# Keeping the last four tiles' FFN activations in SBUF instead of spilling them

### What is the reference?

```python
# x: (16, 2048, 1024); 16 query heads, 4 KV heads, window 512
x = x + layernorm(attention(layernorm(x), Wq, Wkv, Wproj))
h = relu(layernorm(x) @ w1 + b1)          # 1024 -> 4096
x = x + layernorm(h @ w2 + b2)            # 4096 -> 1024
```

### What was edited?

The outputs of the last 32 groups (the last four tiles) are written by ScalarE straight into `hb0`, without the wait for a staging tile's store, and are neither spilled nor loaded. The second FFN takes these four tiles first and then the others in order; it waits for the last activation before it begins. The loads of the other seven blocks of four tiles go into the two places by turns, beginning with the half of `w1`.

```diff
+F_KEPT = NF - 32
+ORDER = list(range(NTILES - 4, NTILES)) + list(range(NTILES - 4))
...
-                if i >= F_LAG:
+                if F_LAG <= i < F_LAG + NTILES - 4:
                     spill_h(2 * (i - F_LAG))
...
-                e.dma_start(out=x1r[j % 3], in_=x1_d[j]).then_inc(S[f"d_x1{j % 3}"], 16)
+                e.dma_start(out=x1r[j % 3], in_=x1_d[ORDER[j]]).then_inc(S[f"d_x1{j % 3}"], 16)
...
-                e.dma_start(out=y_d[j], in_=z[j % 2]).then_inc(S[f"d_o{j % 2}"], 16)
+                e.dma_start(out=y_d[ORDER[j]], in_=z[j % 2]).then_inc(S[f"d_o{j % 2}"], 16)
...
-            def load_h(b):
-                sup_done = 16 * (4 * (b + 1))
+            def load_h(q):
+                sup = q - 1
+                sup_done = 16 * (4 * (sup + 1))
                 e.wait_ge(S["d_h0"], sup_done)
                 e.wait_ge(S["d_h1"], sup_done)
-                if b == 1:
+                if q == 1:
                     e.wait_ge(S["p_f"], NF)
-                if b >= 2:
-                    e.wait_ge(S["p_ff"], 8 * (b - 1))
-                e.dma_start(out=hb[b % 2], in_=h_d[b]).then_inc(S[f"d_hb{b % 2}"], 16)
-
-            for b in range(NSUPER):
-                load_h(b)
+                else:
+                    e.wait_ge(S["p_ff"], 8 * (q - 1))
+                e.dma_start(out=hb[q % 2], in_=h_d[sup]).then_inc(S[f"d_hb{q % 2}"], 16)
+
+            for q in range(1, NSUPER):
+                load_h(q)
...
-                e.wait_ge(S[f"d_hb{b % 2}"], 16 * (b // 2 + 1))
+                if j == 0:
+                    e.wait_ge(S["a_f"], NF)
+                if b >= 1:
+                    e.wait_ge(S[f"d_hb{b % 2}"], 16 * ((b + 1) // 2))
...
-                if f % 4 == 0 and b >= 2:
+                if f % 4 == 0 and 2 <= b < F_KEPT // 4:
                     e.wait_ge(S[f"d_h{b % 2}"], 16 * (b // 2))
-                e.activation(hst[b % 2][:, (f % 4) * 512:(f % 4) * 512 + 512], f_bank(f)[:, :], AF.Relu,
-                             bias=b1f[:, m:m + 1]).then_inc(S["a_f"], 1)
+                dst = hst[b % 2][:, (f % 4) * 512:(f % 4) * 512 + 512] if f < F_KEPT else hb0[:, m * 512:m * 512 + 512]
+                e.activation(dst, f_bank(f)[:, :], AF.Relu, bias=b1f[:, m:m + 1]).then_inc(S["a_f"], 1)
```

### What does the profiler show before the change?

The page is one execution under the profiler, slowest core; times in us unless marked ns, Lnnn a source line. Parts: engine busy times, 40 slices in busy tenths (PEclk is TensorE's granted clock), DMA queues, the critical chain, the costliest instruction groups (busy, mean ns, idle before and its releaser), DMA issues.

```text
span 1656.6 us, 23040 instructions; the slowest of 8 cores (1650.1 to 1656.6 us)
## 1 busy us (share of the span) xinstructions
PE 1500.2 (91%) x7328; PEld 642.8 (39%) x7328; DVE 814.2 (49%) x1522; ACT 683.2 (41%) x1145; POOL 128.7 (8%) x132
## 2 busy tenths in 40 slices
PE   2567789999999988999999999997999999999998
PEld 0222234444444433344444444333444444444443
DVE  2566666556666655556665566531023333333333
ACT  1334556666666644566666666652300000000000
POOL 2011101010110101110010101100000000000000
PEclk8678889999999999999999999999999999999999
DMA  9942112214343352212122121247165245424421
GB/s 186 173 101 77 39 51 90 90 64 111 106 127 103 93 125 76 103 65 77 64 88 91 64 77 64 82 160 267 64 223 177 98 156 179 177 97 158 176 78 47
DMA packets 36788, 184.06 MB, mean 111 GB/s; under 512 B 4112, under 2 KB 4128, under 8 KB 33216
## 3 DMA queue, kind: packets, MB, share of 16 engines
q1 hardware_dynamic: 32400, 117.98, 19.9%
q0 software_dynamic: 4272, 64.60, 15.6%
HBM read 138.00 MB, written 75.50 MB: 129 GB/s over the span
## 4 chain that ended last, share of the span: by engine, by line
PE 82%; ACT 5%; DVE 4%; issue 3%; DMA 3%; ACTq 2%; DVEq 1%; POOL 1%; POOLq 0%; SPq 0%
PE FB L454 24%; PE YS L511 13%; PE SS L511 13%; PE DQ L373 7%; PE YS L417 5%; PE DK L363 4%; PE DK L431 4%; PE SS L396 4%; PE DQ L431 3%; ACT sb_hst L563 3%; PE DQ L454 2%; ACT sb_E L546 2%; DMA sb_wq<-wq 2%; ACTq L521 1%; PE FB L440 1%
## 5 line engine op out<-in xcount | busy, mean ns | idle before, releaser
L454 PE MATMUL FB<-sb_ln3T,sb_w 128*128 128x512 bf16 x1856 | 441.6, 381 | 19.6 <-ACT sb_hst L563 17.1
L546 ACT ACTIVATE sb_E<-SS 128x1024 bf16<-128x1024 f32 x280 | 286.2, 1022 | 112.0 <-PE SS L396 102.0
L454 PEld LDWEIGHTS FB<-sb_ln3T,sb_w 128*128 128x128 bf16 x1856 | 175.6, 98 | 237.5 <-issue 39.8
L563 ACT ACTIVATE sb_hst<-FB,sb_b1f 128x512 bf16<-128x512 f32 x232 | 159.4, 687 | 258.7 <-PE FB L454 248.6
L520 ACT ACTIVATE sb_st<-sb_st,sb_epsc 128x1 f32<-128x1 f32 x128 | 37.0, 289 | 444.3 <-DVE sb_st L790 425.6
L417 PE MATMUL YS<-sb_E,sb_VR 128*128 128x512 bf16 x560 | 159.2, 385 | 5.3 <-DVE sb_yT L695 5.1
L373 PE MATMUL DQ<-sb_wq,sb_lnT 128*128 128x512 bf16 x512 | 124.9, 388 | 8.2 <-DMA sb_wq<-wq 8.2
L396 PE MATMUL SS<-sb_qT,sb_KT 64*128 64x512 bf16 x560 | 112.6, 398 | 19.0 <-ACT sb_E L546 19.0
L785 DVE TENSOR_TENSOR sb_w<-SS,sb_w 128x512 f32<-128x512 f32 x32 | 22.1, 691 | 203.2 <-PE SS L511 114.4
L643 DVE TENSOR_REDUCE sb_st<-sb_sq 128x8 f32<-128x512 bf16 (+1 forms) x96 | 57.0, 593 | 114.0 <-ACT sb_sq L533 114.0
L511 PE MATMUL SS<-sb_w,sb_hb 128*128 128x512 bf16 x512 | 111.8, 379 | 0.0
(11 more groups left out here) (78 smaller groups left out, 1465.4 us busy)
## 6 DMA issues: line engine op xcount, KB each, us to landing
hs<-sb_hst SPq DMA_DIRECT2D x64, 512.0 KB, 3.0
sb_xa<-x SPq DMA_DIRECT2D x32, 512.0 KB, 4.7
sb_xr<-x SPq DMA_DIRECT2D x32, 512.0 KB, 5.4
x1s<-sb_xr SPq DMA_DIRECT2D x32, 512.0 KB, 3.7
sb_hb<-hs POOLq DMA_DIRECT2D x4, 4096.0 KB, 17.4
sb_w<-hs POOLq DMA_DIRECT2D x4, 4096.0 KB, 17.0
sb_w<-x1s SPq DMA_DIRECT2D x32, 512.0 KB, 4.1
y<-sb_w SPq DMA_DIRECT2D x32, 512.0 KB, 2.9
```

Of the source, the lines that this page charges most:

```text
L454: ins = e.matmul(f_bank(f)[:, :], w1[:, off:off + 128], ln3T[sup % 2][:, c * 512:(c + 1) * 512], start=(c == 0), stop=(c == 7))
L546: e.activation(E[n % 4][:, :], SS[:, :], AF.Exp, scale=0.125).then_inc(S["a_exp"], 1)
L563: e.activation(hst[b % 2][:, (f % 4) * 512:(f % 4) * 512 + 512], f_bank(f)[:, :], AF.Relu, bias=b1f[:, m:m + 1]).then_inc(S["a_f"], 1)
```

### What were the times without the change?

| | |
|---|---|
| time, median of 3 | 1660.67 us |
| the profiled execution | 1658.14 us |
| its span, slowest core | 1656.6 us |
| spans of the 8 cores | 1650.1 to 1656.6 us |
| TensorE busy | 1500.2 us, 91% of the span |
| ScalarE busy | 683.2 us, 41% |
| VectorE busy | 814.2 us, 49% |
| share of the chain that ended last | PE 82%, ACT 5%, DVE 4%, DMA 3% |
| spills `hs<-sb_hst` | 64 of 512 KB, 3.0 us to landing (median) |
| loads from `hs` | 8 of 4096 KB, about 17 us to landing (median) |

### What was expected?

The prediction took TensorE alone to set the time after attention, with two store-wait stalls before the second FFN. Saving 10 us less 0.9 for a new wait gave about 9 us: 1651.5 us, range 1647 to 1656.5.

### Did it help?

The edit saved 0.62% of the run time.

The changed kernel took 1649.99 us (median of 4 runs, 1649.35 to 1650.58) against 1660.37 us before (median of 3 runs, 1659.64 to 1660.67): a ratio of 0.9938, 95% interval 0.9919 to 0.9958, so about 10.4 us less. The profiled execution took 1649.94 us, with a span of 1648.4 us on its slowest core. (The execution of before that was profiled took 1658.14 us, some 2.2 us less than its kernel's median, so the two traces lie 8.2 us apart and not 10.4.)

What follows compares the result with a forecast made beforehand.

Steps and rivals of the forecast that it cites:

- The way and the mechanism: Just before the second FFN, groups from f = 224 go to the SBUF tile, wait for no store; saves about 10 us.
- The price of the stalls: First FFN matmul, f = 224 to 255: 65.3 us against 55.4 for 32 groups at 1.73; the missing 10 us is two stalls.
- The new wait: At the second FFN's start, its first matmul needs the last activation: 0.9 us added, once.
- Why the stores were slow: Spills at f = 224 and 228 are slow because w2 loads and the first 4 MB h load share the DMA engines.
- The second FFN gains nothing: Second FFN, 13.81 us per half tile without gap: operands were there in time, TensorE has no idle time to give back.
- the sum: Stretch before the second FFN: 10 us saved less 0.9 for the added wait, about 9 us.
- the 55 us that it gave each later load to hide under: In the second FFN, the later loads keep 55 us of matmuls to hide under.
- The feared loss of clock: Second FFN, 442 us: TensorE without rests granted 2% less clock, costing 9 us and leaving 1660; no separate chance given.

### Why was the prediction right?

**The forecast: about 9 us less, 1651.5 us; measured 1649.99, 10.4 us less than before.** The way and the mechanism were right, and the time lies inside the range of 1647 to 1656.5.

**Main cause.** Before, ScalarE could not write the outputs of the groups f = 224 and f = 228 until spill stores had freed its two staging tiles; it waited 10.1 us for them on the profiled core (some 1 us of each wait it spends between any two groups), and TensorE, which needs ScalarE to empty its PSUM banks, stood still for 6.5 us and then ran its next groups at a lower granted clock (0.50 for the first group, where 1.00 is full speed). The change lets these outputs go to a tile that nothing has to free. That it is the wait, and not the 8 MB of traffic that also went away, is shown by the kernel before with three idle tiles as extra staging places and all transfers kept: 1648.94 us against 1659.68, the whole gain, though its stores there took 15.3 us (median) to land.

**The price of the stalls** was worked out as 65.3 us for 32 groups, less 32 times 1.73: 10 us. It held. Listed one by one on the profiled core: TensorE idle for 2.79 and 3.66 us, and slow groups behind each stall. After the first, one group took 3.54 us, 1.81 more than 1.73; after the second, two took 2.40 and 2.90 us, 1.84 more than two at 1.73. Together that is 10.1 us. In the changed kernel the 32 groups and the new wait take 56.3 us.

**The new wait** for the last activation was put at 0.9 us, and the changed kernel shows 0.91 from the end of the last group to the second FFN's first matmul. The first tile of the second FFN also takes 13.97 us instead of 13.81. The kernel with the extra staging places, which has neither, is 1.05 us faster by the medians (1648.94 against 1649.99); with the two intervals as wide as they are, this agrees with the trace but doesn't prove it.

**Why the stores were slow** was said in one breath: the w2 loads and the 4 MB load of h share the DMA engines. The runs part the two. With the waits kept and the load and the last spills away, the kernel took 1653.36 us: 3.4 us above the changed kernel, which is what the w2 loads alone cost, by holding the first of the two stores for 11.9 to 13.8 us. The second wait goes away with the 4 MB load, as does some 2 us of the first, and the rest of the gain, some 7 us (1659.68 less 1653.36, and about 1 for the new wait that this kernel also has), hangs on it.

**The second FFN gains nothing** from one load less, as said: 442.2 us against 442.0. The prediction called 13.81 us of it half a tile; it is a whole tile of 128 tokens (32 of them make the 442 us). No term of the sum changes by that: the 55 us that it gave each later load to hide under are four such tiles, and no wait for a load shows after.

**The feared loss of clock there did not come.** The prediction's strongest way to no gain was that TensorE, without its rests, would be granted 2% less clock in the second FFN. The granted clock from 1210 to 1640 is 1.00 before and after, so in these runs the stalls had been no rest that the clock needed.

**What was short** is the size: 9 us forecast, 10.4 measured by the medians. The stretch itself gave 9.2 us in the traces, which is the sum as forecast. The remaining 1.2 us is no mechanism that a trace shows: the kernel before ranged from 1658.15 to 1660.67 us, more than that difference. The sum also rests on one core of one execution, the slowest, and it was right to take that one: on the others ScalarE's waits for stores were shorter, down to 5.7 us, and TensorE's idle time was 3.9 to 6.2 us instead of 6.5.

### What carries over to other kernels?

When an engine that empties PSUM waits for a store, ask what else is in the DMA queues at that moment: the store may be fast in the median (3.0 us over the 64 spills here) and five times slower in the one place where bulk loads are issued. More staging places there, or data that needs no staging, give the time back; here the time came back whether or not the traffic itself was removed (1649.99 us without it, 1648.94 with all of it). The price is read on the slowest core, as the wait may differ by core (5.7 to 10.1 us here). Two waits within 20 us of a 1,660 us program don't show in busy shares (TensorE 91% before and after); the waits of the engine in that window show them.

### What did the runs show of the hardware?

A small store beside a bulk load waits long. A 512 KB spill took 2.6 us alone. Spill 54, the store that f = 224 waited for, was issued while the w2 loads (4 MB) ran. Over the eight cores it took 13.8 to 16.6 us in the kernel before, and 11.9 to 13.8 us where the wait was put back and no load of h came behind the w2 loads. Spill 55, issued some 10 us later, took 14.1 to 17.5 us and 3.7 to 5.5 us. The queue rows for 1125 to 1170 (packets, MB, share of 16 engines), first of the kernel before, then of the kernel with the wait put back and that load away:

```profile
q0 software_dynamic: 432, 8.39, 55.6%
q1 hardware_dynamic: 720, 2.62, 14.3%
```

```profile
q0 software_dynamic: 288, 4.19, 31.0%
q1 hardware_dynamic: 435, 1.57, 8.6%
```

Queue 0 is GpSimd's, with w2 (4.19 MB in 288 packets, 14.5 KB each) and the load of h (the difference: 4.20 MB in 144 packets, 29 KB each); queue 1 is SyncE's, with spills of 3.6 KB a packet.

The Trainium skill, "DMA: Bandwidth & Descriptors", section "Queues, rings and completion order", says that each DMA engine goes round the queues that have work for it, one whole packet at a time. If its packets are the profile's, a spill would get by estimate 3.6 / (3.6 + 14.5) = 20% of the bytes beside w2 and 3.6 / (3.6 + 29) = 11% beside the load of h. The trace of the kernel before agrees once a spill moves. These are its queue rows for 1139 to 1145, where spill 54 goes beside w2, and for 1147 to 1157, where spill 55 (and from 1153.75 spill 56 behind it) goes beside the load of h:

```profile
q0 software_dynamic: 106, 1.74, 93.4%
q1 hardware_dynamic: 106, 0.39, 15.9%
```

```profile
q0 software_dynamic: 100, 3.28, 89.8%
q1 hardware_dynamic: 98, 0.40, 9.7%
```

The two queues move nearly as many packets each (106 and 106, then 100 and 98), and the spill gets 0.39 of 2.13 MB, 18%, and then 0.40 of 3.68 MB, 11%. From issue to landing the spills have less than that, for two reasons that the trace shows. Of spill 54, issued at 1132.90, no packet moved between 1133 and 1137, while queue 0 moved 89; why isn't known. And spill 55, issued at 1142.25, came while spill 54 was still under way in the same queue until 1146.7.

A stall can cost TensorE more than its idle time. The slices of the kernel before around the first stall (us; busy time and count of PE, PEld, DVE, ACT, POOL; granted clock, DMA share, GB/s):

```profile
1142.00:1146.00 4.00, 2.84 (x14) 1.08 (x11) 0.00 (x0) 0.17 (x1) 0.00 (x0) 1.00 1.05 357
1146.00:1150.00 4.00, 2.37 (x6) 0.87 (x7) 0.00 (x0) 1.27 (x2) 0.00 (x0) 0.70 1.05 354
1150.00:1154.00 4.00, 4.00 (x17) 1.67 (x16) 0.00 (x0) 1.37 (x2) 0.00 (x0) 0.88 0.99 352
```

After 2.79 us of idle the granted clock falls to 0.70 and 0.88 in the mean of a slice: part of each ran at the lower level, 1.2 GHz, and the rest at 2.4. In the slice from 1147.60 to 1151.00, which holds the slow group alone, it is 0.50. Not every stall is followed by this. On core 3 of the same execution TensorE idled 2.69 us in the second stall, and the next groups ran at the usual pace, with the clock at 1.00 from 1160 to 1165:

```profile
1159.86 1.89 PE L454 MATMUL FB<-sb_ln3T,sb_w 128*128 128x512 bf16 x8 [2.69 <-ACT sb_hst L563]
1161.58 1.89 PE L454 MATMUL DQ<-sb_ln3T,sb_w 128*128 128x512 bf16 x8
```

The idle of 0.9 us that the change adds at the second FFN's start was not followed by such groups: its first 64 matmuls took 13.97 us against 13.81.
